# Reordering the projection window: value projection moved up, query statistic put off to the next window

### Which function is being tuned?

```python
xn = _layernorm(x, axis=-1)                       # x: 16 x 2048 x 1024
q = xn @ Wq.T + bq; k = xn @ Wk.T + bk; v = xn @ Wv.T + bv     # 16 heads of 64
q = apply_rope(q) * scale; k = apply_rope(k)
dots = where(causal, q @ k.T, -1e5)
attn = softmax(dots, axis=-1)
...
weights = thresholded_softmax(xn @ gate_w + gate_b)
x = x + (attn @ v) @ Wo.T + bo + sum_e weights[:, e] * (xn @ expert_w[e] + expert_b[e])
```

### What was edited?

Within a window the order on TensorE was K projection, Q projection, V projection, K statistic, V transposes, Q statistic. It becomes K projection, Q statistic of the window before, V projection, Q projection, K statistic, V transposes. The order on VectorE and ScalarE follows, and two waits guard the buffers of the squares, which now live longer. The last Q statistic of a group is given out after its last window.

```diff
+                def emit_statq(pq):
+                    sqv_p, j_p, win_p = pq
+                    em.wait_val("t", "ss", sqv_p)
+                    em.wait_val("t", "sv", rel.get(("kstatread",), 0))
+                    stqv = em.op("t", lambda t:
+                                 t.matmul(P[7][0:2, 0:512], e2[:, :], qsqbQ[:, :],
+                                          start=True, stop=True), inc="st")
+                    rel[("stqv",)] = stqv
+                    em.wait_val("v", "st", stqv)
...
+                    rel[("statfree",)] = em.val("sv")
...
                     em.wait("s", "sv")
+                    em.wait_val("s", "st", rel.get(("stkv",), 0))
                     skv = em.op("s", lambda sc, j=j, wsl=wsl:
                                 sc.activation(qsqbK[:, :], krotg(j)[:, wsl], AF.Square),
                                 inc="ss")
+                    if rel.get(("pendq",)) is not None:
+                        emit_statq(rel[("pendq",)])
+                        rel[("pendq",)] = None
+                    em.wait_val("t", "sv", rel.get(("vfree",), 0))
+                    proj(P[6], 4 * DM, win, inc="st")
...
                     em.wait("s", "sv")
+                    em.wait_val("s", "st", rel.get(("stqv",), 0))
                     sqv = em.op("s", lambda sc, j=j, wsl=wsl:
                                 sc.activation(qsqbQ[:, :], qrotg(j)[:, wsl], AF.Square),
                                 inc="ss")
-                    em.wait_val("t", "sv", rel.get(("vfree",), 0))
-                    pvv = None
-                    proj(P[6], 4 * DM, win, inc="st")
...
+                    rel[("pendq",)] = (sqv, j, win)
...
-                    em.wait_val("t", "ss", sqv)
-                    em.wait_val("t", "sv", kstatread)
-                    stqv = em.op("t", lambda t:
-                                 t.matmul(P[7][0:2, 0:512], e2[:, :], qsqbQ[:, :],
-                                          start=True, stop=True), inc="st")
...
+            if rel.get(("pendq",)) is not None:
+                emit_statq(rel[("pendq",)])
+                rel[("pendq",)] = None
```

More of the change, by code:

```diff
@@ L385, in proj @@
                               inc=inc if fc == NFC - 1 else None)
+                def emit_statq(pq):
[7 more added lines that the diff above has]
+                    em.wait_val("v", "st", stqv)
+                    if win_p == 0:
+                        em.op("v", lambda v, j_p=j_p:
+                              v.reduce_max(qmax[:, j_p:j_p + 1], P[7][0:2, 0:512], axis=AX.X),
+                              inc="sv")
+                    else:
+                        em.op("v", lambda v: v.reduce_max(kmw[:, :], P[7][0:2, 0:512], axis=AX.X))
+                        em.op("v", lambda v, j_p=j_p:
+                              v.tensor_tensor(qmax[:, j_p:j_p + 1], qmax[:, j_p:j_p + 1],
+                                              kmw[:, :], op=ALU.max), inc="sv")
+                    rel[("statfree",)] = em.val("sv")
                 for win in range(NWIN):
@@ L406, in build_program @@
                                 inc="ss")
+                    if rel.get(("pendq",)) is not None:
[3 more added lines that the diff above has]
+                    proj(P[6], 4 * DM, win, inc="st")
+                    pvv = em.val("st")
+                    em.wait_val("v", "st", pvv)
+                    em.op("v", lambda v, dc=dc:
+                          v.tensor_scalar(vtmp[:, :], P[6][:, 0:512], bvn[:, dc:dc + 1], None,
+                                          op0=ALU.add), inc="sv")
+                    vtmpv = em.val("sv")
+                    rel[("vfree",)] = vtmpv
                     em.wait_val("t", "sv", rel.get(("qfree",), 0))
@@ L440, in build_program @@
                                           start=True, stop=True), inc="st")
+                    rel[("stkv",)] = stkv
                     em.wait_val("v", "st", stkv)
@@ L450, in build_program @@
                                               op=ALU.max), inc="sv")
-                    kstatread = em.val("sv")
+                    rel[("kstatread",)] = em.val("sv")
                     em.wait_val("t", "sv", vtmpv)
```

### What does the profiler show before the change?

The page is one execution under the profiler, slowest core; times in us unless marked ns, Lnnn a source line. Parts: engine busy times, 40 slices in busy tenths (PEclk is TensorE's granted clock), DMA queues, the critical chain, the costliest instruction groups (busy, mean ns, idle before and its releaser), DMA issues.

```text
span 3656.6 us, 34711 instructions; the slowest of 8 cores (3640.2 to 3656.6 us)
## 1 busy us (share of the span) xinstructions
PE 2663.8 (73%) x11720; PEld 1030.1 (28%) x11720; DVE 1087.6 (30%) x1902; ACT 1117.2 (31%) x2608; POOL 188.4 (5%) x365
## 2 busy tenths in 40 slices
PE   1178777787777289979931887777877772998899
PEld 1123222233222034434410332222332220443343
DVE  3335300154000334324343452002550003443343
ACT  3211388511688000000041114874117870000000
POOL 2000000000000200010000000000000001001000
PEclk9988777888787599989955887878886875999999
DMA  4031100010000122241231111000100002213222
GB/s 124 17 44 15 30 5 4 4 29 1 3 5 4 33 61 37 65 95 35 50 112 16 28 28 18 4 5 3 29 1 4 5 4 68 37 35 92 58 41 64
DMA packets 41819, 120.22 MB, mean 33 GB/s; under 512 B 8486, under 2 KB 8616, under 8 KB 36784
## 3 DMA queue, kind: packets, MB, share of 16 engines
q0 software_dynamic: 32432, 101.24, 13.5%
q1 hardware_dynamic: 9216, 16.78, 1.2%
HBM read 157.84 MB, written 16.78 MB: 48 GB/s over the span
## 4 chain that ended last, share of the span: by engine, by line
PE 60%; ACT 15%; DVE 12%; issue 6%; DMA 4%; POOL 2%; DVEq 1%; ACTq 0%; POOLq 0%; SPq 0%
PE P L675 28%; PE P L381 15%; ACT s_ptA L547 6%; PE P L535 5%; ACT s_ptB L550 4%; PE P L561 4%; PE P L566 3%; PE P L542 2%; DMA s_ws<-wex 2%; DVE s_t1b L412 1%; DVE s_t2b L415 1%; DVE s_vtmp L432 1%; DVE s_t1b L417 1%; DMA s_UB<-x 1%; DVE s_onT L639 1%
## 5 line engine op out<-in xcount | busy, mean ns | idle before, releaser
L675 PE MATMUL P<-s_ws,s_xnT 128*128 128x512 bf16 x4096 | 892.0, 381 | 104.9 <-DMA s_ws<-wex 104.9
L381 PE MATMUL P<-s_xnT,s_ws 128*128 128x512 bf16 x2560 | 675.4, 432 | 32.4 <-DMA s_ws<-wvn 27.0
L675 PEld LDWEIGHTS P<-s_ws,s_xnT 128*128 128x128 bf16 x4096 | 402.3, 98 | 594.6 <-issue 118.0
L696 DVE SCALAR_TENSOR_TENSOR s_UB<-P,s_wcol,s_UB 128x512 f32<-128x512 f32 x512 | 384.2, 750 | 613.0 <-PE P L675 613.0
L561 PE MATMUL P<-s_ptA,s_UB 128*65 128x512 bf16 (+3 forms) x640 | 271.1, 424 | 260.8 <-ACT s_ptB L550 255.5
L547 ACT ACTIVATE s_ptA<-P,s_negmh 128x512 bf16<-128x512 f32 (+3 forms) x640 | 398.7, 623 | 161.0 <-PE P L542 103.9
L550 ACT ACTIVATE s_ptB<-P,s_negmh 128x512 bf16<-128x512 f32 (+3 forms) x640 | 396.0, 619 | 0.0
L381 PEld LDWEIGHTS P<-s_xnT,s_ws 128*128 128x128 bf16 x2560 | 273.2, 109 | 426.5 <-issue 203.5
L535 PE MATMUL P<-s_UB 64*128 64x512 bf16 (+3 forms) x1280 | 351.0, 424 | 1.9 <-DVE s_negmh L509 1.9
L394 DVE SCALAR_TENSOR_TENSOR s_t1b<-P,s_bkp,s_Ct 128x512 f32<-128x512 f32 x64 | 48.0, 750 | 844.3 <-PE P L381 844.3
L566 PE MATMUL P<-s_ptB,s_UB 128*65 128x512 bf16 (+3 forms) x640 | 273.1, 427 | 0.0
(11 more groups left out here) (110 smaller groups left out, 1609.1 us busy)
## 6 DMA issues: line engine op xcount, KB each, us to landing
s_ws<-wex POOLq DMA_DIRECT2D x36, 1024.0 KB, 8.2
s_UB<-x POOLq DMA_DIRECT2D x32, 512.0 KB, 3.9
s_UB<-x POOLq DMA_DIRECT2D x64, 256.0 KB, 7.0
out<-s_UB SPq DMA_DIRECT2D x64, 256.0 KB, 2.0
s_ws<-wqp POOLq DMA_DIRECT2D x16, 256.0 KB, 4.8
s_ws<-wqs POOLq DMA_DIRECT2D x16, 256.0 KB, 6.5
s_ws<-wkp POOLq DMA_DIRECT2D x16, 256.0 KB, 7.8
s_ws<-wks POOLq DMA_DIRECT2D x16, 256.0 KB, 8.7
```

Of the source, the lines that this page charges most:

```text
L381: t.matmul(psum[:, 0:512], sl[:, woff + fc * 128: woff + (fc + 1) * 128], xnT[:, fc * L + win * 512: fc * L + (win + 1) * 512], start=(fc ...
L675: t.matmul(bank[:, 0:512], src[:, fc * L + tt * 128: fc * L + (tt + 1) * 128], wslot[slot][:, fc * 512:(fc + 1) * 512], start=(fc == 0), s ...
L696: v.scalar_tensor_tensor(asl, bank[:, 0:512], wcol[:, tt * 8 + e: tt * 8 + e + 1], asl, op0=ALU.mult, op1=ALU.add), inc="sv")
```

### What were the times without the change?

| what | value |
|---|---|
| time, median of 3 runs | 3660.69 us (3658.73 to 3764.44) |
| the profiled execution: its time, and the span of its slowest core | 3658.24 us, 3656.6 us |
| granted TensorE clock, mean of the span (all 8 cores) | 0.839 to 0.842 of full speed |
| TensorE matmul (PE) busy | 2663.8 us, 73% |
| VectorE (DVE) busy | 1087.6 us, 30% |
| ScalarE (ACT) busy | 1117.2 us, 31% |
| projection matmuls (L381), busy | 675.4 us, 2560 instructions |
| DMA, mean | 33 GB/s |

### What was expected?

TensorE was taken to set the pace in the projection windows. Going from 14.03 to 9.7 us a window saves 64 x 4.3 = 275 us; 3660 - 275 = 3385 us, forecast as 3390 us, range 3360 to 3470.

### What happened to the run time?

The edit saved 7.2% of the run time.

The changed kernel takes 3397.03 us (median of 9 runs) against 3658.44 us (10 runs), 261.4 us less; the ratio is 0.928, 95% interval 0.927 to 0.929, so it is 7.2% faster.

The account below looks back on a forecast made before the run.

Parts of the forecast that it names:

- 181.4 us of TensorE's idle time on the path: Projection windows before the change: waits of 139.0 us ahead of the V transposes and 42.4 us ahead of the Q statistic.
- its 275 us: Total saving forecast over 64 projection windows at 4.3 us each: 181 us waits, the rest clock.
- 0.4 us of rest: TensorE's idle time allowed per window ahead of the Q statistic, after the next K projection of 3.4 us.
- 0.50 of its clock after a stop: Projection windows: 2 us behind a stop hold 6 matmuls at granted clock 0.50; an undisturbed stage keeps 1.00.
- The strongest way to no gain: TensorE stands 2 to 3 us behind every K projection, returns at 0.50; time near 3640 us; chance within 2%: 0.04.
- A window was forecast at 9.7 us: Projection window after the change: 42 matmuls x 0.214 + 0.30 for the transposes + 0.4 us rest, against 14.03 before.
- VectorE was said not to take over: Projection windows: VectorE has 99.4 us of work in 201.4 us, about 6.9 us a window, so it doesn't set the pace.

### Why was the prediction right?

**The main cause.** TensorE stood still twice in each of 64 projection windows, ahead of the transposes of V and ahead of the Q statistic (the small matmul whose maximum along the row goes into the softmax's offset). The stops cost twice: their own length, and half the clock for some microseconds behind them. In the window read for the forecast, 4 us behind the stops hold 12 matmuls at a granted clock of 0.59, where 18 would fit at the 0.214 us each of a stage without stops:

```profile
268.70:272.70 4.00, 4.00 (x12) 1.50 (x12) 0.68 (x1) 0.38 (x4) 0.00 (x0) 0.59 0.02 4
```

The change puts other matmuls where the stops were. Of the 261.4 us gained, 153.0 us are waits (139.0 + 42.4 us ahead of the transposes and the Q statistic before, 28.4 us after), and about 109 us are the clock. The second number was measured by itself: with the waits kept at their full length and extra matmuls put into them, the old order took 3547.53 us against 3656.62 us. The two add up to 262 us. That they meet the gain so closely is in part luck: in the changed kernel's own trace the projection matmuls and the Q statistics are busy 93.3 and 7.5 us less, 101 us together, so the clock's share is known to about 8 us.

**The waits were read from the right rows, and they went.** The prediction put 181.4 us of TensorE's idle time on the path. It called 181 us of its 275 us waits and the rest, 94 us, clock, although its own window kept 0.4 us of rest, or 25.6 us in all; by its own terms the shares are 156 and 119 us. Measured are 153.0 us, and 101 to 109 us. The transposes now wait 0.0 us. VectorE reaches the bias of V before its instructions on Q and not behind them: in one window of the changed kernel's timeline it is done at 266.47 us, and the Q projection keeps TensorE busy until the K statistic and the transposes start at 267.81 and 268.12.

**The clock was forecast too.** The prediction held that TensorE comes back at 0.50 of its clock after a stop (1.2 GHz of 2.4 GHz) and stays at 1.00 when it isn't stopped. In the changed kernel 100 us of the projection stage run at 1.00, where they ran at 0.85, and the same 2560 matmuls take 582.1 us of TensorE's time and not 675.4. The Trainium skill, TensorE: Matmul & The Clock Gate, "What's actually happening", says that a gate lets through half or all of the pulses depending on how busy the engine has been; the two levels in these traces and the filled stops agree with it.

**Neither half of the change would have done it.** With the V projection moved up alone the kernel took 3719.23 us, 63 us more than before: the transposes' wait was gone, but the statistic's grew from 42.4 to 241.1 us. With the Q statistic put off alone it took 3605.77 and 3613.79 us, some 47 us less: the transposes still waited 139.2 us and the clock still fell. The halves add up to about +16 us, together they give -261. Both waits hang on the same four VectorE instructions on Q: in a window of the changed kernel it is 4.2 us from the end of the Q projection (267.88) to the K maximum (272.09). In this order on VectorE, something must stand on TensorE behind the Q projection that needs none of them. The change makes that the next window's K projection, and for that both the transposes and the Q statistic must be out of the way. Another order on VectorE, with the K maximum or the bias of V ahead of the instructions on Q and TensorE's order left as it was, was not tried.

**The strongest way to no gain did not come.** It was that the wait only moves behind the K projection, 2 to 3 us in each window, and the time stays near 3640 us. The wait did move there, but at 0.25 us in most windows, because the 16 matmuls of the K projection take 3.63 us of the 4.42 us that lie between the K statistic and the Q statistic.

**Sizes.** The time was forecast at 3390 us, between 3360 and 3470, and came out at 3397.03 us. A window was forecast at 9.7 us and measured at 10.01. The rest ahead of the Q statistic was put at 0.4 us and is 0.25. What was too small is the work itself: 42 matmuls at 0.214 us each, a pitch from another stage. Here 24 projection matmuls take 5.28 us, 0.220 each; each of the two statistics takes some 0.31 us; and behind the K projection its last matmul runs out uncovered (3.63 us for 16, 0.2 us more than 16 at 0.214). These 0.3 us over 64 windows are 20 us. Luck made up for them: the window before was taken as 14.03 us from two neighbours, and the mean of 60 such distances is 14.40 us, against 9.98 after the change. So 4.41 us a window went, forecast were 4.3. What is missing from the 275 us lies at the ends of the four groups of 16 windows: from the first projection matmul of a group to the first matmul behind its last Q statistic, the four together took 937.9 us and now take 675.2, 262.7 us less: 60 x 4.41 = 265 us inside the groups, and ends that are 2 us longer.

**VectorE was said not to take over, and for part of the window it does.** The 6.9 us of work in a window counted busy time alone. In this program VectorE waits for each of its own instructions before the next, and with these gaps of some 0.1 us its chain fills all of the 10.01 us but 1.59 us, ahead of its first instruction on Q. From the end of the Q projection to the Q statistic, 4.35 us, this chain sets the pace: the K projection runs beneath it, and the 0.25 us for which TensorE still rests are at its end.

**What is left of the waits.** Of the 28.4 us, 15.2 are four stops of 3.81 us, one in the last window of each group, where no K projection follows that could cover it; the other 60 windows make 13.2 us, most of them 0.25 us each. The prediction allowed 25.6 us, evenly spread, and did not name the last windows, so that its total comes near is luck.

### What carries over to other kernels?

When TensorE waits for a chain on another engine, ask which independent matmuls can stand in the gap, and move everything that hangs on the chain behind them; moving one of two dependents handed the wait to the other here (V projection alone, 63 us slower) or left the other's in place (Q statistic alone, some 47 us faster). Price a recurring stop by its length and by the clock behind it: compare the busy time of the same matmuls in a stage with stops and in one without. Where no useful matmul is at hand, idle ones in the gap give back the clock's share, here 109 of 261 us.

### What did the runs show of the hardware?

- The clock's share hardly depended on how the standing time was divided: the projection matmuls took 675.4 us with stops of 2.14 us and up to 0.73 us in a window, 680.0 us with 2.14 us alone, and 677.3 us with one of 3.6 to 4.2 us; with a stop of 0.25 us, or two of 0.31 and 0.19 us, they took 582.1 and 572.6 us.
- The same stop did not always bring the clock down: with the Q statistic put off alone, 2.14 us ahead of the transposes were followed by 16 matmuls in about 5.3 us in nearly every window, but behind the first window of two groups by 16 in 3.63 us at a granted clock of 1.00.
- Matmuls that nobody reads were worth more than their cost: 640 of them, busy for 121.6 + 38.7 us, made the kernel 109 us faster, since they ran in time that was lost anyway.
